# Staging the second projection inputs and x in columns of the adjacency buffer that load last, with the gates of the loads moved

## The chip, the cores and the metric

One core of one Trainium2 chip. The metric is the device time of one execution in microseconds, the median of several runs.

## The reference

Four graph layers on one adjacency `adj` (4096 x 4096, entries 0 or 1) and `x` (4096 x 128), each followed by a residual addition and a layer norm. The change acts at the start of the first one, a graph attention:

```python
in_fts = jnp.einsum('ne,he->nh', inlayer2, W1)          # inlayer2 4096 x 256
f1 = in_fts @ w2 + b2
f2 = in_fts @ w3 + b3
logits = adj_mat * (f1[:, None] + f2[None, :])
bias_mat = -1000000000.0 * (1.0 - (adj_mat > 0).astype(jnp.float32))
coefs = jax.nn.softmax(jax.nn.leaky_relu(logits, 0.01) + bias_mat, axis=1)
vals = coefs @ inlayer                                   # inlayer is x
# then x = layernorm(x + vals); diffusion: inv_deg * A' @ x @ W.T + b, relu;
# Chebyshev filter: four products with adj and theta; last layer: adj @ x
```

## The kernel before

The whole adjacency, turned, is kept in SBUF as fp8 in one buffer of 32 tiles (128 sources each) by 4096 columns. It is filled by 64 loads on GpSimd's queue, each of 2 tiles by 1024 columns (1 MB of fp32 in HBM, converted on the way to 256 KB); 16 loads fill one span of 1024 columns for all 32 tiles, and the attention goes through the four spans in turn. For each tile of a span VectorE makes the weights (`weigh`, line 677) and TensorE multiplies them with x in two fp16 parts (lines 1173 to 1176).

The inputs of the projection (`in2`, 4 MB, four chunks) and x (`x_stage`, 2 MB, four chunks) come in at the start on SyncE's queue and lie for a while inside the adjacency buffer, in its last twelve tiles. These tiles are written by loads 10 to 15 of every span, so load 10 waits until all eight rows of f are computed (TensorE, line 1150), and load 14 until all 32 tiles of x have been turned into the scaled parts `y` (VectorE, line 709). At most eight loads are outstanding. GpSimd also adds up x (`add_x`) between the first ten loads, and squares theta before load 14.

Of the kernel before, what the change touches and what calls it, by code (L numbers as in the profile page):

```python
# [24 lines left out]
def gnn_kernel(nc, adj_blocks, x_nodes, in2_t, w1, w32, wt, theta, row_params, out):  # L25
    fp32 = mybir.dt.float32
# [3 lines left out]
    ALU = mybir.AluOpType  # L30
# [4 lines left out]
    N = 4096  # L35
    D = 128
    P = 128
    T = N // P
# [19 lines left out]
    SPAN = 1024  # L58
    SPANS = N // SPAN
# [3 lines left out]
    LOADS_PER_SPAN = T // LOAD_TILES  # L63
# [5 lines left out]
    CHUNK_TILES = T // SPANS  # L69
    QUAD = 4  # L70
    QUADS = T // QUAD
    WIDE = QUAD * D
    GW = 2 * D + 1

    with ExitStack() as ctx:
# [6 lines left out]

        adj8 = sb("adj8", [P, T * N], fp8)
        adj3 = adj8[:, :].rearrange("p (t n) -> p t n", t=T)
        in2 = adj8[:, (T - 12) * N:(T - 4) * N].bitcast(fp32).rearrange("p (c e n) -> p c e n", c=SPANS, e=2)
        x_stage = adj8[:, (T - 4) * N:].bitcast(fp32).rearrange("p (t d) -> p t d", t=T)
        xh = sb("xh", [P, T * DX])
        x3 = xh[:, :].rearrange("p (t d) -> p t d", t=T)
        y_parts = xh[:, :].bitcast(fp16).rearrange("p (t q d) -> p t q d", t=T, q=2)
# [13 lines left out]
        x_wide = work[:, 5 * SPAN:6 * SPAN]  # L103
# [11 lines left out]
        v_wide = tmp[:, 1024:1024 + 2 * P].rearrange("p (e n) -> p e n", e=2)  # L115
# [57 lines left out]
        in2_in = [sem(f"in2_in{c}") for c in range(SPANS)]  # L173
# [13 lines left out]
        f_row_done = sem("f_row_done")  # L187
# [92 lines left out]
        def f_row_bank(q):  # L280
            return bank[(3, 4, 5, 6)[q % 4]]
# [42 lines left out]
        @block.sync  # L324
        def _(sp):
            sp.dma_start(w1_sb[:, :], w1).then_inc(weights_in[0], 16)
            for c in range(SPANS):
                sp.dma_start(in2[:, c, :, :], in2_t[:, c, :, :]).then_inc(in2_in[c], 16)
                if c >= 1:
                    tiles = slice((c - 1) * CHUNK_TILES, c * CHUNK_TILES)  # L330
                    sp.dma_start(x_stage[:, tiles, :], x_nodes[:, tiles, :]).then_inc(x_in[c - 1], 16)
            tiles = slice((SPANS - 1) * CHUNK_TILES, T)
            sp.dma_start(x_stage[:, tiles, :], x_nodes[:, tiles, :]).then_inc(x_in[SPANS - 1], 16)
            sp.dma_start(wt_sb[:, :], wt).then_inc(weights_in[3], 16)
            sp.dma_start(th[:, :], theta.rearrange("p k d -> p (k d)")).then_inc(weights_in[4], 16)
            def load_residual(c):

                if c >= 1:
                    sp.wait_ge(h1_ready, SPAN_TILES * c)
                else:  # L340
                    sp.wait_ge(norms_done, 1)
                sp.dma_start(xr, x_nodes[:, c * SPAN_TILES:(c + 1) * SPAN_TILES, :]).then_inc(xr_in, 16)

            for c in range(SPANS):
                load_residual(c)


            sp.wait_ge(flag_ready, 1)
            with sp.If(sp.value_load(flag[0:1, 0:1], min_val=0, max_val=1)):
                sp.wait_ge(att_done, SPANS)  # L350
                sp.wait_ge(xr_in, 16 * SPANS)
                sp.dma_start(x3[:, :, 0:D], x_nodes).then_inc(careful_x3_in, 16)
                for c in range(SPANS):
                    if c >= 1:
                        sp.wait_ge(careful_done, c)
                    sp.dma_start(xr, x_nodes[:, bass.ds(c * SPAN_TILES, SPAN_TILES), :]).then_inc(careful_x_in, 16)
                    for sweep in range(2):
                        if sweep == 1:
                            for s in range(2):
                                sp.wait_ge(careful_used[s], (c + 1) * PAIRS + 1)  # L360
                        with sp.Fori(0, PAIRS) as pair:
                            for s in range(2):
                                source = sp.snap(pair * 2 + s)

                                if sweep == 0:
                                    sp.wait_ge(careful_used[s], c * PAIRS + pair + 1)
                                else:
                                    sp.wait_ge(careful_ready, c * T + pair * 2 * LOAD_TILES + 1)
                                sp.dma_start(stage[:, s, :, :], adj_blocks[c, source, :, :, :])\
                                    .then_inc(careful_in[s], 16)  # L370
            out_tiles = out.rearrange("(t p) d -> p t d", p=P)
            stored = [0, 0]
            for c in range(QUADS):
                for a, b in tile_groups(-1, c):
                    sp.wait_ge(out_ready, sum(stored) + 1)
                    if a > 0:
                        sp.wait_ge(out_stored[c % 2], 16 * stored[c % 2])
                    stored[c % 2] += 1
                    sp.dma_start(out_tiles[:, c * QUAD + a:c * QUAD + b, :],
                                 out_slot(c)[:, a * D:b * D].rearrange("p (t d) -> p t d", t=b - a))\  # L380
                        .then_inc(out_stored[c % 2], 16)
            for s in range(2):
                sp.wait_ge(out_stored[s], 16 * stored[s])
# [3 lines left out]
        def _(pool):  # L387
# [23 lines left out]
            def x_step(ins):  # L411

                x_steps[0] += 1
                ins.then_inc(x_wide_ready, 1)
                pool.wait_ge(x_wide_ready, x_steps[0])

            def add_x(k):

                pool.wait_ge(x_in[k], 16)
                more = x_stage[:, k * CHUNK_TILES:(k + 1) * CHUNK_TILES, :].rearrange("p t d -> p (t d)")  # L420
                if k == 1:
                    pool.wait_ge(x_in[0], 16)
                    x_step(nc.gpsimd.tensor_tensor(x_wide, x_stage[:, 0:CHUNK_TILES, :].rearrange("p t d -> p (t d)"),
                                                   more, ALU.add))
                else:
                    x_step(nc.gpsimd.tensor_tensor(x_wide, x_wide, more, ALU.add))

            pool.wait_ge(in2_in[1], 16)
            load_adj(0)
# [18 lines left out]
            def theta_squares():  # L448

                pool.wait_ge(weights_in[3], 16)  # L450
                pool.wait_ge(weights_in[4], 16)
                nc.gpsimd.tensor_tensor(squares[:, 0:D], wt_sb[:, :], wt_sb[:, :], ALU.mult).then_inc(squares_ready, 1)
                for k in range(ORDERS):
                    last = nc.gpsimd.tensor_scalar(th[:, k * D:(k + 1) * D], th[:, k * D:(k + 1) * D], COEFF[k], 1.0,
                                                   ALU.mult, ALU.mult)
                last.then_inc(pool_step, 1)
                pool.wait_ge(pool_step, 1)
                nc.gpsimd.tensor_tensor(squares[:, D:], th[:, :], th[:, :], ALU.mult).then_inc(squares_ready, 1)

            pool.wait_ge(f_row_done, QUADS)  # L460
            for load in range(10, LOADS):
                if load == 14:
                    theta_squares()
                    pool.wait_ge(y_ready, T)
                load_adj(load)
                if load == LIMITS_AT:
                    pool.wait_ge(limits_ready, 1)
                    pool.wait_ge(y_squared, 1)
                    nc.gpsimd.partition_all_reduce(limits[:, 5:8], limits[:, 2:5], P, RMAX)\
                        .then_inc(limits_reduced, 1)  # L470
# [646 lines left out]
        def _(pe):  # L1117
            mm = nc.tensor.matmul
# [10 lines left out]
            for e in range(2):  # L1129
                last = mm(bank[5][:, e * P:(e + 1) * P], w1_sb[:, e * P:(e + 1) * P], w32_sb, start=True, stop=True)  # L1130
# [12 lines left out]
            def f_row(q):  # L1143

                if q % 2 == 0:
                    pe.wait_ge(in2_in[q // 2], 16)
                if q >= 4:
                    pe.wait_ge(u_high_ready, q - 3)
                for e in range(2):
                    last = mm(f_row_bank(q)[:, :], v_wide[:, e, :],  # L1150
                              in2[:, q // 2, e, q % 2 * WIDE:(q % 2 + 1) * WIDE], start=(e == 0), stop=(e == 1))
                last.then_inc(f_row_done, 1)

            def theta_norms():
# [38 lines left out]
            for c in range(SPANS):  # L1193
# [23 lines left out]
                for t in range(SPAN_TILES):  # L1217
                    for q in range(2):
                        last = mm(att_acc(c, t), alone_row, alone_x[:, q, :], start=False, stop=False,  # L1219
                                  skip_group_check=True)  # L1220
# [4 lines left out]
            with pe.If(pe.value_load(flag[0:1, 0:1], min_val=0, max_val=1)):  # L1225
                pe.wait_ge(careful_ones, 1)
                for c in range(SPANS):
                    pe.wait_ge(diag_ready, c + 1)
                    for t in range(SPAN_TILES):
                        b, o = 6 + t // QUAD, t % QUAD * P  # L1230
                        last = mm(bank[b][:, o:o + P], ones[:, :], diag[:, t, :], start=True, stop=True)
                    last.then_inc(f1_spread, 1)
                    for j0, count in ((0, 1), (1, T - 1)):
                        with pe.Fori(j0, j0 + count) as j:
                            pe.wait_ge(careful_ready, c * T + j + 2)
                            for t in range(SPAN_TILES):
                                last = mm(att_acc(1, t), careful_weight[:, t * P:(t + 1) * P],
                                          x3[:, bass.ds(j, 1), :].rearrange("p a d -> p (a d)"),
                                          start=(j0 == 0 and t % PER_BANK == 0), stop=False, skip_group_check=True)
# [85 lines left out]
            for q in range(ORDERS):  # L1325
                src = parts[(q + 1) % 2]
                plain = q == ORDERS - 1
                for c in range(QUADS):
                    n = q * QUADS + c
# [34 lines left out]
                    for u in range(QUAD):  # L1364
                        last = accumulate(u, range(split, T))
                        if not plain:
                            last = finish(u)
# [41 lines left out]
```

## Time and profile before

| | |
|---|---|
| time, median of 3 runs | 973.91 us (972.74 to 974.6) |
| the profiled execution: its own time / its span | 974.74 us / 972.9 us |
| TensorE busy | 940.4 us, 97% of the span |
| VectorE busy | 449.8 us, 46% |
| ScalarE busy | 123.1 us, 13% |
| GpSimd busy | 67.4 us, 7% |
| chain that ended last | TensorE 87%, VectorE 8%, issue 3%, DMA 1% |
| queue of the adjacency loads | 17408 packets, 16.78 MB |
| hardware queue (in2, x, out and others) | 6400 packets, 11.01 MB |

The span is the profiled execution from its first instruction to its last. A share of busy time is an average over stages: TensorE is busy 12.02 us of the first 15, 10.30 of the next 15, 13.17 of 15 between 45 and 60 us, and 19.87 of 20 between 80 and 100 us. In the same stretches VectorE is busy 1.08, 13.17, 14.28 and 19.72 us. The attention ends near 230 us.

### The profile page before, as it was taken

Reading aid. Unit: us, or ns where it says so; the run is one execution under the profiler, and the core shown is the slowest. Engines: PE = TensorE matmul, PEld = TensorE weight load, DVE = VectorE, ACT = ScalarE, POOL = GpSimd, SP = SyncE. Lnnn points to the kernel's source line nnn. Section 1 sums busy time; section 2 is a strip of 40 time slices with the busy share of each in tenths; the row PEclk is TensorE's granted clock in tenths of the full one; section 3 lists DMA queues with packets and bytes.
Section 4 is the critical chain, followed back from the end, with each engine's and each line's share of the span. In section 5 each row is a group of like instructions: output and inputs, shape, how many; then the busy total and the mean of one; then the engine's idle time right before and its main releaser. Section 6 shows DMA issues by size and latency. Waiting matters only on the chain.

```text
span 972.9 us, 21786 instructions
## 1 busy us (share of the span) xinstructions
PE 940.4 (97%) x9818; PEld 851.1 (87%) x9818; DVE 449.8 (46%) x1066; ACT 123.1 (13%) x284; POOL 67.4 (7%) x98
## 2 busy tenths in 40 slices
PE   7889999997999999999999999999999999999997
PEld 4789999996888888899999999999999999988886
DVE  3999999993464656211112222122122343443233
ACT  4451101011511111000000000000000000000000
POOL 4642322000000000000000000000000000000000
PEclk9899999998999999999999999999999999999999
DMA  9979999900000000000000000000000000000000
GB/s 303 108 81 106 122 106 122 101 22 2 2 2 1 2 1 1 2 1 1 1 1 1 2 1 1 1 1 1 2 1 1 1 1 1 1 12 11 23 23 22
DMA packets 24176, 29.10 MB, mean 30 GB/s; under 512 B 1440, under 2 KB 22432, under 8 KB 23584
## 3 DMA queue, kind: packets, MB, share of 16 engines
q0 software_dynamic: 17408, 16.78, 18.4%
q1 hardware_dynamic: 6400, 11.01, 3.1%
q8 instruction: 64, 1.05, 0.5%
q10 hardware_dynamic: 288, 0.13, 0.1%
q14 instruction: 16, 0.13, 0.0%
HBM read 76.15 MB, written 2.10 MB: 80 GB/s over the span
## 4 chain that ended last, share of the span: by engine, by line
PE 87%; DVE 8%; issue 3%; DMA 1%; ACT 0%; POOL 0%; DVEq 0%; POOLq 0%
PE bank L1341 57%; PE bank L1287 12%; DVE work L677 5%; PE bank L1175 4%; PE bank L1173 4%; PE bank L1176 4%; PE bank L1351 3%; DMA adj<-adj_blocks 1%; PE bank L1250 1%; PE bank L1264 1%; PE bank L1281 1%; DVE xh L709 1%; DVE tmp L763 1%; DVE stats L773 1%; PE bank L1219 0%
## 5 line engine op out<-in xcount | busy, mean ns | idle before, releaser
L1341 PE MATMUL bank<-work,adj 128*128 128x256 f16 x5120 | 580.5, 273 | 0.0
L1341 PEld LDWEIGHTS bank<-work,adj 128*128 128x128 fp8e4 x5120 | 501.2, 98 | 56.7 <-DVE work L1031 0.3
L1173 PE MATMUL bank<-xh,work 128*128 (+1 forms) x1024 | 180.6, 221 | 13.4 <-DVE work L677 13.1
L1084 DVE SCALAR_TENSOR_TENSOR h<-bank,scales,h 128x256 f32<-128x256 f32 x64 | 31.0, 484 | 340.3 <-ACT h L645 340.3
L1175 PE MATMUL bank<-xh,work 128*128 (+1 forms) x1024 | 180.3, 224 | 0.0
L1176 PE MATMUL bank<-xh,work 128*128 (+1 forms) x1024 | 180.2, 220 | 0.0
L677 DVE SCALAR_TENSOR_TENSOR work<-h,r_words,adj 128x1024 f32<-128x1024 f32 x128 | 163.5, 1315 | 5.6 <-PE bank L1176 3.4
L1287 PE MATMUL bank<-work,adj 128*128 128x257 f16 x1024 | 118.3, 274 | 0.6 <-DVE work L948 0.6
L1173 PEld LDWEIGHTS bank<-xh,work 128*128 128x128 f16 x1024 | 99.8, 97 | 17.6 <-issue 17.6
L1287 PEld LDWEIGHTS bank<-work,adj 128*128 128x128 fp8e4 x1024 | 100.3, 98 | 15.2 <-DVE work L948 0.9
L1176 PEld LDWEIGHTS bank<-xh,work 128*128 128x128 f16 x1024 | 102.6, 100 | 0.0
L1175 PEld LDWEIGHTS bank<-xh,work 128*128 128x128 f16 x1024 | 100.5, 98 | 1.1 <-issue 0.7
L645 ACT ACTIVATE h<-bank,scales 128x256 f32<-128x256 f32 x64 | 30.4, 474 | 416.4 <-PE bank L1351 416.4
L406 POOL DMA_DIRECT2D adj<-adj_blocks x64 | 46.3, 725 | 86.7 <-DMA adj<-adj_blocks 62.0
L1351 PE MATMUL bank<-th_scaled,xh 128*128 128x128 f32 x256 | 49.5, 275 | 0.0
L1351 PEld LDWEIGHTS bank<-th_scaled,xh 128*128 128x128 f32 x256 | 38.7, 191 | 1.5
L1084 DVE SCALAR_TENSOR_TENSOR h<-bank,h 128x256 f32<-128x256 f32 x16 | 6.8, 424 | 62.3 <-ACT h L645 62.3
L987 DVE COPY e_cols<-tmp 128x1 f32<-128x1 f32 x32 | 4.8, 151 | 48.5 <-ACT tmp L623 48.2
L1112 DVE TENSOR_TENSOR work<-h,work 128x512 f16<-128x512 f32 x32 | 22.2, 692 | 1.1
L1077 DVE TENSOR_TENSOR h<-work 128x512 f32<-128x512 f16 x32 | 22.1, 690 | 0.9
L623 ACT COPY tmp<-bank 128x129 f32<-128x129 f32 x32 | 8.6, 268 | 87.8 <-PE bank L1287 87.8
L1150 PE MATMUL bank<-adj,tmp 128*128 128x512 f32 x32 | 17.0, 668 | 2.0 <-DMA adj<-in_t 2.0
(152 smaller groups left out, 413.8 us busy)
## 6 DMA issues: line engine op xcount, KB each, us to landing
adj<-adj_blocks POOLq DMA_DIRECT2D x64, 256.0 KB, 19.6
adj<-in_t SPq DMA_DIRECT2D x4, 1024.0 KB, 9.8
adj<-x_nodes SPq DMA_DIRECT2D x4, 512.0 KB, 14.3
tmp<-x_nodes SPq DMA_DIRECT2D x4, 512.0 KB, 5.1
out<-h SPq DMA_DIRECT2D x7, 256.0 KB, 2.2
th<-theta SPq DMA_DIRECT2D x1, 320.0 KB, 21.6
out<-h SPq DMA_DIRECT2D x2, 128.0 KB, 1.8
w_sb<-w SPq DMA_DIRECT2D x1, 128.0 KB, 2.5
```

What stands on the lines that cost most here:

```text
L406: pool.dma_start(adj_target(load), adj_blocks[load // LOADS_PER_SPAN, load % LOADS_PER_SPAN, :, :, :])\
L645: nc.scalar.mul(low_sums(n, pair), sums(n)[pair][:, :, 1, :], scale).then_inc(acc_low, 1)
L677: stt(weight[:, n % SLOTS, :], u_words[:, c * SPAN:(c + 1) * SPAN], r_words[:, j:j + 1], adj3[:, j, c * SPAN:(c + 1) * SPAN], ALU.max, ALU ...
L1077: step(tt(old_b3, old[:, tiles, 0, :], old[:, tiles, 1, :], ALU.add))
L1084: last = stt(new_b3[:, 2 * pair:2 * pair + 2, :], sums(n)[pair][:, :, 0, :], scale, low_sums(n, pair), ALU.mult, ALU.add)
L1112: tt(dst[:, tiles, 1, :], new_b3, dst[:, tiles, 0, :], ALU.subtract).then_inc(parts_ready, 1)
L1173: mm(att_acc(c, t), top, y_top, start=(first and t % PER_BANK == 0), stop=False, skip_group_check=True)
L1175: mm(att_acc(c, t), top, y_rest, start=False, stop=False, skip_group_check=True)
L1176: last = mm(att_acc(c, t), rest, y_top, start=False, stop=False, skip_group_check=True)
L1287: last = mm(diff_bank(t)[:, 0:GW], adj3[:, j, t * P:(t + 1) * P], gparts[:, j, :], start=(j == 0), stop=(j == T - 1))
L1341: last = mm(sums(n)[u // 2][:, u % 2, :, :].rearrange("p q d -> p (q d)"), adj3[:, j, t * P:(t + 1) * P], src[:, j, :, :].rearrange("p q d ...
L1351: return mm(sums(n)[u // 2][:, u % 2, 0, :], h2t[:, t * P:(t + 1) * P], th_scaled[:, q * D:(q + 1) * D], start=False, stop=False, skip_gro ...
```

## The change

`in2` and `x_stage` become views of fp32 words in columns 2048 to 3071 and 3072 to 3583 of all 32 tiles of the adjacency buffer, that is, in the third and fourth span. A partition's share of one chunk of `in2`, 8 KB, lies in eight pieces of 1 KB, where it was one stretch; that of a chunk of x, 4 KB, in eight pieces of 512 B. The wait for the rows of f moves from load 10 to load 32 (the first of the third span), and the wait for y from load 14 to load 48 (the first of the fourth). Arithmetic is unchanged; TensorE and GpSimd read the staged data with a stride.

```diff
-        in2 = adj8[:, (T - 12) * N:(T - 4) * N].bitcast(fp32).rearrange("p (c e n) -> p c e n", c=SPANS, e=2)
-        x_stage = adj8[:, (T - 4) * N:].bitcast(fp32).rearrange("p (t d) -> p t d", t=T)
+        adj_words = adj8[:, :].bitcast(fp32).rearrange("p (t n) -> p t n", t=T)
+        SPAN_WORDS = SPAN // 4
+        IN2_ROWS = SPAN // SPAN_WORDS
+        in2 = adj_words[:, :, 2 * SPAN_WORDS:3 * SPAN_WORDS]
+        x_stage = adj_words[:, :, 3 * SPAN_WORDS:3 * SPAN_WORDS + D]
...
-                sp.dma_start(in2[:, c, :, :], in2_t[:, c, :, :]).then_inc(in2_in[c], 16)
+                sp.dma_start(in2[:, c * 2 * IN2_ROWS:(c + 1) * 2 * IN2_ROWS, :],
+                             in2_t[:, c, :, :].rearrange("p e (r n) -> p (e r) n", r=IN2_ROWS)).then_inc(in2_in[c], 16)
...
-                more = x_stage[:, k * CHUNK_TILES:(k + 1) * CHUNK_TILES, :].rearrange("p t d -> p (t d)")
+                more = x_stage[:, k * CHUNK_TILES:(k + 1) * CHUNK_TILES, :]
+                wide = x_wide.rearrange("p (t d) -> p t d", t=CHUNK_TILES)
...
-                    x_step(nc.gpsimd.tensor_tensor(x_wide, x_wide, more, ALU.add))
+                    x_step(nc.gpsimd.tensor_tensor(wide, wide, more, ALU.add))
...
-            pool.wait_ge(f_row_done, QUADS)
             for load in range(10, LOADS):
                 if load == 14:
                     theta_squares()
+                if load == 2 * LOADS_PER_SPAN:
+                    pool.wait_ge(f_row_done, QUADS)
+                if load == 3 * LOADS_PER_SPAN:
                     pool.wait_ge(y_ready, T)
                 load_adj(load)
...
-                    last = mm(f_row_bank(q)[:, :], v_wide[:, e, :],
-                              in2[:, q // 2, e, q % 2 * WIDE:(q % 2 + 1) * WIDE], start=(e == 0), stop=(e == 1))
+                    first = (q // 2 * 2 + e) * IN2_ROWS + q % 2 * IN2_ROWS // 2
+                    last = mm(f_row_bank(q)[:, :], v_wide[:, e, :], in2[:, first:first + IN2_ROWS // 2, :],
+                              start=(e == 0), stop=(e == 1))
```

## Rows read from the trace of the kernel before

**Rows 1.** The waits, 0 to 80 us: who <- whom, us in total, times, longest.

```profile
POOL adj L406 <- DVE xh L709: 12.2, 1, 12.2
...
PE bank L1173 <- DVE work L677: 9.6, 11, 2.2
...
POOL adj L406 <- PE bank L1150: 7.1, 1, 7.1
...
DVE work L677 <- DMA adj<-adj_blocks: 1.7, 1, 1.7
```

**Rows 2.** The timeline, 0 to 80 us: first load and first weights (start, duration).

```profile
11.04 3.18 POOL L406 DMA_DIRECT2D adj<-adj_blocks  x4
...
21.69 3.19 DVE L677 SCALAR_TENSOR_TENSOR work<-h,r_words,adj 128x1024 f32<-128x1024 f32 x1 [1.72 <-DMA adj<-adj_blocks]
```

**Rows 3.** The DMA queues, 0 to 45 us: packets, MB, share of 16 engines' 45 us.

```profile
q1 hardware_dynamic: 1584, 6.82, 39.0%
q10 hardware_dynamic: 288, 0.13, 1.1%
```

More of the change, by code:

```diff
@@ L419, in add_x @@
                 pool.wait_ge(x_in[k], 16)
-                more = x_stage[:, k * CHUNK_TILES:(k + 1) * CHUNK_TILES, :].rearrange("p t d -> p (t d)")
+                more = x_stage[:, k * CHUNK_TILES:(k + 1) * CHUNK_TILES, :]
+                wide = x_wide.rearrange("p (t d) -> p t d", t=CHUNK_TILES)
                 if k == 1:
                     pool.wait_ge(x_in[0], 16)
-                    x_step(nc.gpsimd.tensor_tensor(x_wide, x_stage[:, 0:CHUNK_TILES, :].rearrange("p t d -> p (t d)"),
-                                                   more, ALU.add))
+                    x_step(nc.gpsimd.tensor_tensor(wide, x_stage[:, 0:CHUNK_TILES, :], more, ALU.add))
                 else:
-                    x_step(nc.gpsimd.tensor_tensor(x_wide, x_wide, more, ALU.add))
+                    x_step(nc.gpsimd.tensor_tensor(wide, wide, more, ALU.add))
             pool.wait_ge(in2_in[1], 16)
```

## The prediction

> The time is set by TensorE from about 80 us on; before that VectorE, making the weights and the parts of y, is the one that TensorE waits for. The change acts only in this head. It takes away two waits of GpSimd, 7.1 us for the rows of f and 12.2 us for y [rows 1], so the adjacency loads run some 15 to 19 us ahead of where they ran. But nobody was waiting for those loads: VectorE waited for the adjacency once, 1.7 us, for load 0 [rows 1, 2], which neither gate holds back. The 19.3 us are off the path and bring 0.
>
> What is left is the very start. The staged inputs come in pieces of 1 KB and 512 B. A packet of the hardware queue took 0.390 * 16 * 45 / 1584 = 0.177 us for 4.3 KB, one of the small queue 0.027 us for 0.45 KB [rows 3]; by estimate from these, 1 KB takes 0.05 us, so a chunk of in2 (1024 pieces over 16 engines) takes 3.2 us where it took 2.8: the first row of f, and all behind it, comes 0.4 us later, and the last chunk of x about 3 us later, which has slack. Against that, load 0 took 10.7 us from issue to first use [rows 2], behind large packets; with smaller ones beside it, it may land sooner and give back up to the 1.7 us. Sum: +0.4 less about 0.8, so -0.4 us.
>
> The strongest way to the other side: the engines handle the eightfold number of pieces worse than the estimate, the first rows of f and load 0 come 3 us late, VectorE's whole head shifts by it, and the kernel takes 977 us.
>
> I predict 973.5 us, with a range of 969.5 to 978.5 us; chances 0.27 for faster by over 0.2%, 0.46 for within 0.2%, 0.27 for slower by over 0.2%.

## The result and the profile after

| | before | after |
|---|---|---|
| median | 973.77 us (972.38 to 975.37, 20 runs) | 975.79 us (974.32 to 976.89, 20 runs) |
| ratio to before | | 1.0021, 95% interval 1.0015 to 1.0027 |
| profiled execution: its own time / its span | 974.74 / 972.9 us | 975.79 / 974.0 us |

The change made the kernel 2.0 us slower. Lines were added above the code in question, so line 677 is now 683, 406 is 410, 709 is 715, 1173 is 1180, 1150 is 1157. The waits of the first 80 us of the kernel after:

```profile
POOL work L430 <- DMA adj<-x_nodes: 16.7, 1, 16.7
...
ACT xh L530 <- DMA adj<-x_nodes: 5.4, 1, 5.4
...
PE bank L1166 <- POOL tmp L462: 4.1, 1, 4.1
PE bank L1180 <- DVE work L683: 4.0, 5, 1.9
...
DVE work L683 <- DMA adj<-adj_blocks: 0.6, 1, 0.6
```

The two waits of GpSimd for its gates [rows 1] are gone, and so is most of VectorE's wait for load 0. In their place stand long waits for x: GpSimd 16.7 us (its wait at the same add was 1.8 us before) and ScalarE 5.4 us (none before); and TensorE waits 4.1 us for the squares of theta, which it didn't before. The first load and the first weights [rows 2] in the timeline after:

```profile
11.63 3.17 POOL L410 DMA_DIRECT2D adj<-adj_blocks  x4
...
20.69 1.28 DVE L683 SCALAR_TENSOR_TENSOR work<-h,r_words,adj 128x1024 f32<-128x1024 f32 x1 [0.56 <-DMA adj<-adj_blocks]
```

The load is issued 0.6 us later and used 1.0 us sooner. The hardware queue over the first 45 us [rows 3] moves the same 6.82 MB in 5.5 times the packets:

```profile
q1 hardware_dynamic: 8752, 6.82, 52.5%
```

Where x comes in can be read from GpSimd, which adds it up. Its timeline before, with the second and third add at 21.46 and 25.57 us:

```profile
21.46 2.34 POOL L426 TENSOR_TENSOR work<-work,adj 128x1024 f32<-128x1024 f32 x1 [1.76 <-DMA adj<-x_nodes]
24.10 1.45 POOL L406 DMA_DIRECT2D adj<-adj_blocks  x2 [0.30 <-POOL work L426]
25.57 2.35 POOL L426 TENSOR_TENSOR work<-work,adj 128x1024 f32<-128x1024 f32 x1
```

and after, 16 us later, with what follows from it: load 10 goes out only at 51.6 us (42.9 before, in spite of its gate), the squares of theta are done at 60.9 (51.6 before), and the loads from 14 on follow at 60.9 (63.8 before):

```profile
37.44 2.33 POOL L430 TENSOR_TENSOR work<-work,adj 128x1024 f32<-128x1024 f32 x1 [16.71 <-DMA adj<-x_nodes]
...
51.60 2.91 POOL L410 DMA_DIRECT2D adj<-adj_blocks  x4
...
58.84 2.10 POOL L462 TENSOR_TENSOR tmp<-th 128x640 f32<-128x640 f32 x1
60.89 5.76 POOL L410 DMA_DIRECT2D adj<-adj_blocks  x8
```

The two queues in stretches of 5 us (packets, MB, share of the 16 engines' 5 us). Before, 15 to 20 us:

```profile
q1 hardware_dynamic: 249, 1.04, 54.4%
q0 software_dynamic: 241, 0.25, 51.8%
```

After, first 10 to 15 us, where the hardware queue is alone, then 20 to 25, 25 to 30 and 30 to 35 us:

```profile
q1 hardware_dynamic: 2182, 1.63, 113.6%
...
q0 software_dynamic: 416, 0.39, 82.9%
q1 hardware_dynamic: 413, 0.40, 29.0%
...
q0 software_dynamic: 439, 0.42, 88.3%
q1 hardware_dynamic: 439, 0.23, 21.7%
...
q0 software_dynamic: 437, 0.43, 90.3%
q1 hardware_dynamic: 439, 0.22, 21.7%
```

The reader is to compare the packets of one stretch: wherever both queues have work they move one for one, 249 to 241 before, 439 to 439 after, whatever their size. A packet of the adjacency takes 0.883 * 16 * 5 / 439 = 0.16 us. So a piece of 512 B of x, which takes 0.217 * 16 * 5 / 439 = 0.04 us itself, costs 0.2 us.

On VectorE the changed kernel first gains. In the timeline before, GpSimd's adds fall on the first tiles and stretch their operations (tile 1 is shown, 1.27 us after the change), so tiles 8 and 9 start at 43.38 and 46.92 us:

```profile
24.95 4.07 DVE L677 SCALAR_TENSOR_TENSOR work<-h,r_words,adj 128x1024 f32<-128x1024 f32 x1
...
43.38 1.28 DVE L677 SCALAR_TENSOR_TENSOR work<-h,r_words,adj 128x1024 f32<-128x1024 f32 x1
...
46.92 1.29 DVE L677 SCALAR_TENSOR_TENSOR work<-h,r_words,adj 128x1024 f32<-128x1024 f32 x1
```

Then it pays for the late x. In the timeline after, the weights of tile 8 start at 35.70 us; then it waits for the columns of f, behind ScalarE's wait for x, and its next operation stretches to 2.90 us while GpSimd adds:

```profile
35.70 1.28 DVE L683 SCALAR_TENSOR_TENSOR work<-h,r_words,adj 128x1024 f32<-128x1024 f32 x1
40.89 0.16 DVE L696 COPY f_cols<-bank 128x4 f32<-128x4 f32 x1 [3.91 <-PE bank L1145]
...
41.03 2.90 DVE L709 TENSOR_TENSOR r_words<-r_full,r_words 128x8 f16<-128x8 f32 x1
...
44.55 1.26 DVE L683 SCALAR_TENSOR_TENSOR work<-h,r_words,adj 128x1024 f32<-128x1024 f32 x1
...
66.69 1.29 DVE L683 SCALAR_TENSOR_TENSOR work<-h,r_words,adj 128x1024 f32<-128x1024 f32 x1 [1.81 <-PE bank L1183]
```

Of the lead of 7.7 us at tile 8, 2.4 us are left at tile 9. They are gone at tile 17 (63.60 us for 63.42 before): GpSimd's remaining sums over x and its work on theta now fall on these tiles, and the parts of y behind tile 9, for one, took 2.16 us where most such pairs take 0.60. The last line is the next loss: tile 18 waits 1.81 us for TensorE, which had stood still for theta. Tile 25, before and after:

```profile
77.17 3.66 DVE L677 SCALAR_TENSOR_TENSOR work<-h,r_words,adj 128x1024 f32<-128x1024 f32 x3
```

```profile
79.29 1.26 DVE L683 SCALAR_TENSOR_TENSOR work<-h,r_words,adj 128x1024 f32<-128x1024 f32 x1
```

These 2.1 us are still there at the end of the attention (231.29 for 229.16 us). Behind it the profiled execution of before, which was itself 1.0 us above its median, took 1.0 us more than that of after, so the two spans differ by only 1.1 us.

### The profile page after: what moved, and what is told of

Same layout as the page of the kernel before. It is cut to its first block, busy times and chain, and to the rows that moved or that the text cites. A ratio compares the mean times of both kernels' runs of the same rounds, so it can differ in the third digit from the quotient of the medians.

```text
span 974.0 us, 21786 instructions
## 1 busy us (share of the span) xinstructions
PE 940.3 (97%) x9818; PEld 852.2 (87%) x9818; DVE 447.6 (46%) x1066; ACT 122.8 (13%) x284; POOL 66.6 (7%) x98
## 4 chain that ended last, share of the span: by engine, by line
PE 88%; DVE 4%; DMA 3%; POOL 2%; issue 1%; SPq 1%; ACT 0%; DVEq 0%
PE bank L1348 57%; PE bank L1294 12%; PE bank L1182 4%; PE bank L1180 4%; PE bank L1183 4%; PE bank L1358 3%; DMA adj<-x_nodes 3%; DVE work L683 2%; PE bank L1257 1%; PE bank L1271 1%; PE bank L1288 1%; SPq L331 1%; DVE tmp L769 1%; DVE stats L779 1%; POOL adj L410 1%
## 5 line engine op out<-in xcount | busy, mean ns | idle before, releaser
L683 DVE SCALAR_TENSOR_TENSOR work<-h,r_words,adj 128x1024 f32<-128x1024 f32 x128 | 159.2, 1282 | 6.3 <-PE bank L1183 5.2
L1098 DVE SCALAR_TENSOR_TENSOR h<-h,scales 128x512 f32<-128x512 f32 x24 | 18.0, 751 | 0.9
```

The lines of the kernel that those rows point to most:

```text
L683: stt(weight[:, n % SLOTS, :], u_words[:, c * SPAN:(c + 1) * SPAN], r_words[:, j:j + 1], adj3[:, j, c * SPAN:(c + 1) * SPAN], ALU.max, ALU ...
```

## The experiments

**Pieces alone.** The kernel before, with the staging left in the last twelve tiles and the gates at loads 10 and 14; only the chunks lie interleaved there, so that they arrive in pieces of 1 KB and 512 B.

```diff
-        in2 = adj8[:, (T - 12) * N:(T - 4) * N].bitcast(fp32).rearrange("p (c e n) -> p c e n", c=SPANS, e=2)
-        x_stage = adj8[:, (T - 4) * N:].bitcast(fp32).rearrange("p (t d) -> p t d", t=T)
+        in2 = adj8[:, (T - 12) * N:(T - 4) * N].bitcast(fp32).rearrange("p (i c n) -> p c i n", i=8, c=SPANS)
+        x_stage = adj8[:, (T - 4) * N:].bitcast(fp32).rearrange("p (i k d) -> p k i d", i=CHUNK_TILES, k=SPANS)
...
```

> The kernel before with one part of the change: the inputs of the projection arrive in pieces of 1 KB and x in pieces of 512 B, but inside the same last twelve tiles, with the old gates at loads 10 and 14. Theory (each small packet of the hardware queue waits for one long packet of the adjacency queue, so the last chunks of x come late): the second add of x on GpSimd starts near 37 us where it started at 25.6 or earlier, the ninth tile's neighbour (tile 9) is weighed near 44.5 us, and the time is about 975.8 us (975.0 to 976.6), as with the whole change. Rival (the loads that run early through the moved gates do the harm): the gates are old here, so 973.8 us.

Measured: 975.5 us against 973.31 us, ratio 1.0021 (1.0011 to 1.003), the same as of the whole change. GpSimd's second add in its timeline:

```profile
37.40 2.33 POOL L426 TENSOR_TENSOR work<-work,adj 128x1024 f32<-128x1024 f32 x1 [16.02 <-DMA adj<-x_nodes]
```

Tile 9 was weighed at 44.54 us. Neither the placement nor the gates are needed for the loss. With the pieces come the strided reads of the staged data by the engines; that these aren't the cause is shown by the last experiment, where they stay.

**Gates back.** The kernel after, with the gates where they were.

```diff
+            pool.wait_ge(f_row_done, QUADS)
             for load in range(10, LOADS):
                 if load == 14:
                     theta_squares()
-                if load == 2 * LOADS_PER_SPAN:
-                    pool.wait_ge(f_row_done, QUADS)
-                if load == 3 * LOADS_PER_SPAN:
                     pool.wait_ge(y_ready, T)
```

> The changed kernel with the two gates put back to loads 10 and 14, the placement and the pieces as changed. Theory of the packets: load 10 was not issued before 51.6 us even without its gate, and y is ready near 61 us, so nothing moves: about 975.8 us (975.0 to 976.6). Rival (the moved gates do the harm): 973.8 us.

Measured: 976.05 us against 973.31 us, ratio 1.0026 (1.0017 to 1.0036): the harm stays. Load 10 went out at 51.53 us without waiting for f, and load 14 waited 3.05 us for y (61 us had been expected for y, it was near 63.9), without harm to the time. This shows that the moved gates do no harm; loads that really run 15 to 19 us earlier occur in none of these runs.

**Adjacency held back.** The kernel after, with one wait more ahead of load 0.

```diff
             pool.wait_ge(in2_in[1], 16)
+            pool.wait_ge(x_in[3], 16)
             load_adj(0)
```

> The changed kernel, with the first adjacency load held back until the last chunk of x has landed. Theory of the packets: alone the hardware queue moves some 2100 small packets in 5 us (so in the changed kernel from 5 to 15 us), where beside the adjacency it moved 439; the 3300 left at 15 us are through in 8 us, and the last chunk of x lands near 23 us where it landed near 38. Rival (small pieces are slow by themselves, or the issuing queue is): it lands near 35 us even alone. Time: the first weights come near 28.5 us where they came at 20.7, but the later waits for x go; about 977 us (974 to 980).

Measured: 982.29 us against 973.31 us, ratio 1.0095 (1.008 to 1.0111); slower than the range given. The queues, 15 to 20 and 20 to 25 us, where now only one has work, and the first load:

```profile
q1 hardware_dynamic: 2181, 1.62, 113.4%
...
q1 hardware_dynamic: 1634, 1.07, 80.7%
```

```profile
24.34 3.17 POOL L410 DMA_DIRECT2D adj<-adj_blocks  x4 [12.55 <-DMA adj<-x_nodes]
```

All of x had landed by 24.3 us, in the same small pieces that took beyond 37 us beside the adjacency. So pieces aren't that slow by themselves; the packets between them are. The time was underestimated by some 5 us. The first weights came at 30.07 us, 1.6 us later than expected, and the adds of x again fell on the first tiles (3.69 us for tile 1); how the 5 us divide wasn't worked out.

**Theta later.** The kernel after, with TensorE's product of the squares of theta five tiles further down.

```diff
-                    if c == 0 and j == 13:
+                    if c == 0 and j == 18:
                         theta_norms()
```

> The changed kernel, with TensorE's product of the squares of theta put after tile 18 of the first span where it stood after tile 13. If the late x costs time through GpSimd's order (its adds of x, then the loads, then the squares of theta, for which TensorE waited 4.1 us), that wait goes, and about 1.8 us with it: 974.0 us (973.4 to 974.8). If it costs through VectorE alone (waits for f and operations stretched while GpSimd computes), the time stays at 975.5 us or above.

Measured: 974.37 us against 973.31 us, ratio 1.0007 (0.9998 to 1.0016). Between a half (by the medians) and two thirds (by the ratios) of the loss is back; all eleven times (973.64 to 974.51 us) lie below the lowest with the pieces alone (974.95 us), taken in the same session. x is as late as after the change (second add at 37.39 us), but TensorE doesn't stand still for theta, and in this trace tile 25 starts at 77.39 us, 0.2 us later than before the change. TensorE in stretches of 5 us (columns: stretch, length, busy us and instructions of TensorE, of its weight loads, VectorE, ScalarE, GpSimd, then granted clock, DMA share, GB/s), 55 to 70 us, of the kernel after:

```profile
55.00:60.00 5.00, 2.03 (x33) 1.73 (x30) 5.00 (x9) 1.47 (x3) 4.64 (x7) 1.00 1.12 105
60.00:65.00 5.00, 3.92 (x16) 2.53 (x17) 4.88 (x7) 3.03 (x5) 5.00 (x7) 0.50 1.11 99
65.00:70.00 5.00, 5.00 (x75) 5.00 (x74) 3.31 (x4) 0.52 (x1) 2.36 (x4) 0.82 1.06 154
```

and of this one:

```profile
55.00:60.00 5.00, 3.23 (x52) 2.83 (x50) 5.00 (x9) 1.44 (x3) 4.63 (x7) 1.00 1.12 107
60.00:65.00 5.00, 3.07 (x48) 2.75 (x48) 5.00 (x8) 3.04 (x5) 5.00 (x7) 1.00 1.08 95
65.00:70.00 5.00, 4.97 (x67) 4.38 (x68) 5.00 (x6) 0.73 (x2) 2.37 (x4) 1.00 1.07 96
```

The idle time before theta is followed by a stretch at a granted clock of 0.50 (1.2 GHz), and VectorE, busy 3.31 us of 5, waits for its slots. Without it the clock is 1.00 in all three stretches (2.4 GHz) and VectorE is busy throughout. How the 1.81 us divide between the standstill and the clock wasn't tested. One trace bears on it: with the pieces alone TensorE stood still for the same 4.1 us, but the granted clock from 60 to 65 us was 0.66 and then 1.00, and VectorE waited only 0.88 us.

**Half the pieces of x.** The kernel after, with x lying two tiles to a row: 2048 pieces of 1 KB where there were 4096 of 512 B.

```diff
-        x_stage = adj_words[:, :, 3 * SPAN_WORDS:3 * SPAN_WORDS + D]
+        x_rows = adj_words[:, 0:T // 2, 3 * SPAN_WORDS:4 * SPAN_WORDS]
+        x_pairs = x_rows.rearrange("p r (b d) -> p r b d", b=2)
...
```

> The changed kernel with one size changed: x lies two tiles to a row, so its pieces are 1 KB and half as many (2048 where they were 4096); placement, gates and the input of the projection as changed. Theory of the packets, by count: chunk 2 of x ends with packet 5632 of the hardware queue where it ended with 7168; about 4700 are through by 15 us and 960 more by 20 us, before most of the long packets of the adjacency stand in between, so the second add of x on GpSimd starts near 21.5 us (at most 25) where it started at 37.4, and chunk 3 lands near 27 us. VectorE's wait of 3.9 us before tile 9 and TensorE's 4.1 us for the squares of theta go, and the time is that of before or 0.4 us above: 973.3 to 974.3 us. If the order of packets isn't the cause (placement or the strided reads are), half the pieces change little: 975 us or above.

Measured: 973.02 us against 973.84 us, ratio 0.999 (0.9981 to 0.9999). The time came out 0.3 us below the range expected, and the landing was misjudged. GpSimd's adds, and VectorE's tiles 7, 8 and 9 (tile 7 is stretched by the third add; between 7 and 8 stand the parts of y, 2.98 us, and before 9 the columns of f, without a wait):

```profile
30.09 2.43 POOL L431 TENSOR_TENSOR work<-work,adj 128x1024 f32<-128x1024 f32 x1 [9.79 <-DMA adj<-x_nodes]
...
36.57 3.02 POOL L431 TENSOR_TENSOR work<-work,adj 128x1024 f32<-128x1024 f32 x1 [2.31 <-DMA adj<-x_nodes]
```

```profile
37.30 3.38 DVE L684 SCALAR_TENSOR_TENSOR work<-h,r_words,adj 128x1024 f32<-128x1024 f32 x1
...
43.51 1.54 DVE L684 SCALAR_TENSOR_TENSOR work<-h,r_words,adj 128x1024 f32<-128x1024 f32 x1
...
45.91 1.29 DVE L684 SCALAR_TENSOR_TENSOR work<-h,r_words,adj 128x1024 f32<-128x1024 f32 x1
```

The second add came at 30.1 us, not 21.5: fewer packets were through by 15 us than counted (1738 of 1 KB in the last 5 us, where 2182 smaller ones went), and in both kernels GpSimd's add started well after the chunk's own last packet by that count (6006 packets gone for a count of 5632 here, 8350 for 7168 after the change). The direction holds: the add starts 7.3 us sooner than after the change, ScalarE doesn't wait for x, TensorE doesn't wait for theta, and tile 25 starts at 76.96 us, 0.2 us sooner than before the change.

## Why the prediction was wrong

The forecast was 973.5 us, 0.4 us faster, as the sum of a first row of f 0.4 us later and a first adjacency load that lands sooner (0.8 us back); all else was put at nothing. Measured were 975.79 us against 973.77: the number lies inside the stated range (969.5 to 978.5 us), but only because the range is wide, for the change went the other way by a path that the prediction had priced at nothing.

The main cause of the 2.0 us is the size of the pieces in which the staged inputs arrive. The 16 DMA engines take packets from the hardware queue (in2 and x) and from the adjacency's queue one for one: 439 and 439 in 5 us, of 0.23 and 0.42 MB. Before the change a packet of the hardware queue brought some 4 KB each turn; after it, 1 KB or 512 B. Pieces not through when the adjacency starts crawl at the pace of the long packets (0.16 us each), and the third chunk of x, added at 21.5 us before, was added at 37.4 us. With the small pieces alone put into the kernel before, placement and gates untouched, the ratio was 1.0021 (1.0011 to 1.003), that of the whole change; with the adjacency held back until x was in, all of x had landed by 24.3 us (at a time of 982.29 us, since the first weights then came 9.4 us later than in the changed kernel); with the pieces of x doubled to 1 KB, placement, gates and strided reads as changed, the loss was gone (973.02 us, ratio 0.999, 0.9981 to 0.9999).

- **That the moved gates bring nothing: right as far as it was tested, but not as told.** With the gates put back into the changed kernel the ratio to before was 1.0026 (1.0017 to 1.0036), against 1.0021 (1.0015 to 1.0027) without. The loads were to run some 15 to 19 us ahead, though, and they didn't: load 10, held up behind the late adds of x on GpSimd, went out at 51.6 us where it had gone at 42.9, and load 14 at 60.9 where it had gone at 63.8. That loads really so much earlier would bring nothing rests on VectorE's waits before the change (1.7 us for load 0, none for a later one); no run shows it.
- **That load 0 lands sooner, up to 1.7 us: right, and it fits the same rule.** VectorE's first weights started 1.0 us sooner (20.69 for 21.69 us). In both kernels the two queues share the turns (249 to 241 packets from 15 to 20 us before, 413 to 416 from 20 to 25 us after), and the hardware queue's packet takes 0.17 us of a turn before (0.544 * 16 * 5 / 249) and 0.06 us after (0.290 * 16 * 5 / 413). The prediction saw this side, but did not turn the sentence round: what the adjacency gains per turn, x loses.
- **That the last chunk of x comes about 3 us late, which has slack: this is the step that failed.** The pieces were priced as if their queue were alone, by their own time of about 0.05 us. That price was fair for the stretch in which it is alone (2182 packets in 5 us, 0.04 us each), and a chunk of in2 did come about on time: TensorE began on it at 7.05 us, 7.65 before. But once the adjacency's packets were under way, from about 17 us on, each piece cost 0.2 us. So the third chunk of x came some 16 us late, where 3 us had been forecast for the last. That has no slack, for ScalarE then waited 5.4 us for it, and the columns of f queued behind ScalarE (VectorE waited 3.9 us).
- **That the first row of f comes 0.4 us later:** ScalarE took it up 0.6 us later (11.50 for 10.90 us), because GpSimd's constants, which it waits for, came 0.6 us later (why isn't shown); TensorE began on it 0.6 us sooner. The size was nearly right, the reason wasn't.
- **What the late x cost, and where the rest went.** GpSimd's adds and its first loads moved away from the first tiles, whose operations had been stretched by them (3.19 and 4.07 us before, 1.28 and 1.27 after), so at tile 8 the changed kernel was 7.7 us ahead. At tile 9 it was 2.4 us ahead, having waited for f and then met the adds after all, and at tile 17 no longer, GpSimd's further work having fallen on the tiles between. The squares of theta, behind the adds on GpSimd, were done at 60.9 us for 51.6; TensorE stood still for them 4.1 us, then ran at a granted clock of 0.50 (1.2 GHz), and VectorE waited 1.81 us for it. At tile 25 the changed kernel was 2.1 us behind (79.29 for 77.17 us), and so it stayed: the end of the attention, where TensorE sets the pace, was 2.1 us later (231.29 for 229.16 us). With the product for theta put five tiles further down, x as late as ever, the kernel took 974.37 us (ratio 1.0007, 0.9998 to 1.0016), and in its trace tile 25 came 0.2 us later than before: so at least half of the loss runs over theta.
- **The other side as told, 977 us by engines that handle small pieces worse,** had the right sign but the wrong path: neither the first row of f nor load 0 was 3 us late.

On the order of packets, the Trainium skill, "DMA: Bandwidth & Descriptors", section "Queues, rings and completion order", says that each engine goes round the queues that have work, a packet at a time. The trace agrees, if the packets that the profile counts are taken for it: 413 to 416, 439 to 439 and 439 to 437 in three stretches of 5 us.

The Trainium skill, "SBUF — State Buffer", section "SBUF: two separate sides", says that a VectorE operation with two inputs in SBUF and a GpSimd operation that reads SBUF exclude each other. The trace agrees that one stretches beside the other: the weights of one tile took 4.07 us while GpSimd added 2.35 us, and 1.28 us elsewhere.

## What to carry to other kernels

When two DMA queues are busy at once, count packets, not bytes: a queue with small pieces gets the same number of turns and a fraction of the bytes, so staging into strided columns is cheapest while its queue is alone. Price a late arrival by everything that is queued in program order behind it on the engine that waits, here the squares of theta behind the adds of x. And a wait taken away is worth nothing if nobody waits for what it releases, as the 19.3 us at the two gates here.

## What the runs showed of the hardware

- Two queues move packets one for one, from 249 to 241 (where the hardware queue's are of about 4 KB) to 439 to 439 (512 B).
- Alone, from 10 to 15 us, pieces of 512 B and 1 KB moved 1.63 MB (325 GB/s by the profile), pieces of 1 KB only, as in the run with the pieces of x doubled, 1.74 MB (348 GB/s), and the large ones of before 2.12 MB (424 GB/s): small pieces cost 18 to 23% of the rate by themselves, and far more beside another queue (0.22 MB in 5 us).
- With many small pieces waiting, the instruction that issues the next load takes long: SyncE's for the load of W took 17.66 us in the kernel after, 3.16 us with the adjacency held back, and 0.44 us before. Theta, next in order, was issued only at 34.0 us (6.15 before). The lines of after and before:

```profile
16.32 17.66 SPq L338 DMA_DIRECT2D wt_sb<-wt  x1
```

```profile
5.67 0.44 SPq L334 DMA_DIRECT2D wt_sb<-wt  x1
```

- With GpSimd's later sums over x out of the way VectorE needed 15.0 us from its first weights to those of tile 8, where it had needed 21.7: its operations on two or three inputs took 1.28 us without and up to 4.07 us beside them.
